# Sixteen more experts of two token tiles as three fp32r products

## What was changed

Experts 16 to 31 of tiles 2 and 3 become three fp32r products as well. The rounded `ue` of those experts goes to a buffer of its own, its rest to three places: `ue_lo_b`, `ue_lo_c`, and `ue` itself for the last three pairs. ScalarE casts, GpSimd subtracts for eight of the sixteen pairs (three as before, five new) and for the weights of experts 16 to 31, and VectorE subtracts for the last three pairs, one each in rounds 12, 13 and 14. What VectorE and ScalarE did for tile 4 alone goes away.

```diff
+        ue_lo_c = nc.alloc_sbuf_tensor_at("ue_lo_c", [128, 4, D], F32R, offset=dense_base + 4 * 2 * SPLIT_E * D)
+        ue_hi_b = sb("ue_hi_b", [128, EX - SPLIT_E, D], F32R)
+        ue_lo_b = sb("ue_lo_b", [128, 6, D], F32R)
 ...
 # GpSimd
+            for n in range(LATE_OWN):                     # LATE_OWN = 5
+                c = SPLIT_E // 2 + n
+                pool.wait_ge(ue_top, c + 1)
+                pool.wait_ge(ue_dve, n + 1)
+                nc.gpsimd.tensor_tensor(pair_lo(c), up_part(ue, c), pair_hi(c).bitcast(F32),
+                                        ALU.subtract).then_inc(ue_pool, 1)
+            for i in range(SPLIT_FROM * FIRST, len(rounds)):
+                n = i - SPLIT_FROM * FIRST + 1
+                pool.wait_ge(w_top_b, n)
+                pool.wait_ge(w_rest, n)
+                nc.gpsimd.tensor_tensor(weighted(sil_r, i, 1), weighted(sil, i, 1), w_hi_of(i, 1).bitcast(F32),
+                                        ALU.subtract).then_inc(w_rest_b, 1)
 # ScalarE
+            for c in range(SPLIT_E // 2, EX // 2):
+                nc.scalar.copy(pair_hi(c), up_part(ue, c)).then_inc(ue_top, 1)
 ...
-                nc.scalar.copy(of_round(w_hi(j), i), weighted(sil, i)).then_inc(w_top, 1)
-                if j == TILES - 1:
-                    nc.scalar.copy(of_round(w_end, i), weighted_end(sil, i)).then_inc(w_end_top, 1)
-                if j == TILES - 2:
-                    for c in range(2 * (i - n_end + FIRST), 2 * (i - n_end + FIRST) + 2):
-                        nc.scalar.copy(up_part(ue_hi_end, c), up_part(ue[:, SPLIT_E:EX, :], c)).then_inc(end_top, 1)
+                nc.scalar.copy(w_hi_of(i, 0), weighted(sil, i, 0)).then_inc(w_top, 1)
+                nc.scalar.copy(w_hi_of(i, 1), weighted(sil, i, 1)).then_inc(w_top_b, 1)
 # VectorE, in the loop over rounds
-                if j == TILES - 1:
-                    dve.wait_ge(w_end_top, i - n_end + 1)
-                    chain(nc.vector.tensor_tensor(weighted_end(sil_r, i), weighted_end(sil, i),
-                                                  of_round(w_end.bitcast(F32), i), ALU.subtract), w_end_rest)
 ...
-                if i == len(rounds) - 1:
-                    for c in range((EX - SPLIT_E) // 2):
 ...
-                        chain(nc.vector.tensor_tensor(up_part(ue_end[:, SPLIT_E:EX, :], c), up_part(ue[:, SPLIT_E:EX, :], c),
-                                                      up_part(ue_hi_end.bitcast(F32), c), ALU.subtract), end_rest)
+                if 12 <= i < 15:
+                    c = EX // 2 - 15 + i
+                    dve.wait_ge(pe_out, 2)
+                    dve.wait_ge(ue_top, c + 1)
+                    chain(nc.vector.tensor_tensor(pair_lo(c), up_part(ue, c), pair_hi(c).bitcast(F32),
+                                                  ALU.subtract), end_rest)
 # TensorE, experts(j, lo, hi, n_g)
-                    if j < SPLIT_FROM or e >= SPLIT_E:
+                    if j < SPLIT_FROM:
                         last = mm(acc, sil[:, e, own], ue[:, e, :], start=False, stop=(e == EX - 1))
                         continue
+                    if e == SPLIT_E:
+                        pe.wait_ge(w_rest_b, n_g - SPLIT_FROM * FIRST)
+                        if j == SPLIT_FROM:
+                            pe.wait_ge(ue_pool, POOL_PARTS + LATE_OWN)
+                    if j == SPLIT_FROM and e == EX - 6:
+                        pe.wait_ge(end_rest, 3)
+                    top_u, rest_u = pair_hi(e // 2)[:, e % 2, :], pair_lo(e // 2)[:, e % 2, :]
+                    mm(acc, w_hi(j)[:, e, :], top_u, start=False, stop=False)
+                    mm(acc, w_hi(j)[:, e, :], rest_u, start=False, stop=False)
+                    last = mm(acc, sil_r[:, e, own], top_u, start=False, stop=(e == EX - 1))
 ...
-    nc = _bacc.Bacc("TRN2", target_bir_lowering=False, num_devices=1)
+    nc = _bacc.Bacc("TRN2", target_bir_lowering=False, num_devices=1, dynamic_dma_scratch_size=1024)
```

More of the change, by code:

```diff
@@ L59 @@
 POOL_PARTS = 3
+LATE_OWN = 5
 EPS = 1e-5
@@ L177, in vit_tower @@
         ue_lo = nc.alloc_sbuf_tensor_at("ue_lo", [128, SPLIT_E, D], F32R, offset=dense_base + 4 * SPLIT_E * D)
-        w_end = nc.alloc_sbuf_tensor_at("w_end", [128, EX - SPLIT_E, Q * valid(TILES - 1)], F32R, offset=dense_base + 4 * 2 * SPLIT_E * D)
+        ue_lo_c = nc.alloc_sbuf_tensor_at("ue_lo_c", [128, 4, D], F32R, offset=dense_base + 4 * 2 * SPLIT_E * D)
+        ue_hi_b = sb("ue_hi_b", [128, EX - SPLIT_E, D], F32R)
+        ue_lo_b = sb("ue_lo_b", [128, 6, D], F32R)
         ue_end = nc.alloc_sbuf_tensor_at("ue_end", [128, EX, D], F32R, offset=ue_base)
@@ L184, in w_hi, with pair_hi, pair_lo @@
             at_j = (j - SPLIT_FROM) % 2 * 128
-            return sil_r[:, 0:SPLIT_E, at_j:at_j + Q * valid(j)]
+            return sil_r[:, :, at_j:at_j + Q * valid(j)]
+        def pair_hi(c):
+            return (ue_hi, ue_hi_b)[c // 8][:, 2 * (c % 8):2 * (c % 8) + 2, :]
+        def pair_lo(c):
+            if c < 8:
+                return ue_lo[:, 2 * c:2 * c + 2, :]
+            if c < 11:
+                return ue_lo_b[:, 2 * (c - 8):2 * (c - 8) + 2, :]
+            if c < 8 + LATE_OWN:
+                return ue_lo_c[:, 2 * (c - 11):2 * (c - 11) + 2, :]
+            return ue_end[:, 2 * c:2 * c + 2, :]
         def of_round(tile, i):
@@ L190, in of_round, with weighted, w_hi_of @@
             return tile.rearrange("p e (q t) -> p e q t", q=Q)[:, :, :, t0:t0 + w]
-        def weighted(tile, i):
+        def weighted(tile, i, half):
             j = rounds[i][0]
[L195 to L202, removed]
+            return of_round(tile[:, half * SPLIT_E:(half + 1) * SPLIT_E, j * 128:j * 128 + Q * valid(j)], i)
+        def w_hi_of(i, half):
+            return of_round(w_hi(rounds[i][0])[:, half * SPLIT_E:(half + 1) * SPLIT_E, :], i)
         def up_part(tile, c):
@@ L310, in vit_tower @@
         lg_ready, lg_exp, slots_ready = sem("lg_ready"), sem("lg_exp"), sem("slots_ready")
-        end_top, end_rest, w_end_top, w_end_rest, pe_part = (
-            sem("end_top"), sem("end_rest"), sem("w_end_top"), sem("w_end_rest"), sem("pe_part"))
+        end_rest, w_top_b, w_rest_b = sem("end_rest"), sem("w_top_b"), sem("w_rest_b")
         ue_top, ue_pool, ue_dve, w_top, w_rest = (
@@ L925, in weighted_rest @@
                 dve.wait_ge(w_top, i - SPLIT_FROM * FIRST + 1)
-                chain(nc.vector.tensor_tensor(weighted(sil_r, i), weighted(sil, i),
-                                              of_round(w_hi(rounds[i][0]).bitcast(F32), i), ALU.subtract), w_rest)
+                chain(nc.vector.tensor_tensor(weighted(sil_r, i, 0), weighted(sil, i, 0),
+                                              w_hi_of(i, 0).bitcast(F32), ALU.subtract), w_rest)
             def up_rest(c):
@@ L1251, in experts @@
                     pe.wait_ge(ue_dve, -(-hi // 2) - POOL_PARTS)
-                if j == TILES - 1 and lo == SPLIT_E:
-                    pe.wait_ge(w_end_rest, len(rounds) - n_end)
                 for e in range(lo, hi):
[L1255 to L1262, removed]
-                    if j < SPLIT_FROM or e >= SPLIT_E:
+                    if j < SPLIT_FROM:
                         last = mm(acc, sil[:, e, own], ue[:, e, :], start=False, stop=(e == EX - 1))
                         continue
-                    mm(acc, w_hi(j)[:, e, :], ue_hi[:, e, :], start=False, stop=False)
-                    mm(acc, w_hi(j)[:, e, :], ue_lo[:, e, :], start=False, stop=False)
-                    mm(acc, sil_r[:, e, own], ue_hi[:, e, :], start=False, stop=False)
+                    if e == SPLIT_E:
[8 more added lines that the diff above has]
+                    last = mm(acc, sil_r[:, e, own], top_u, start=False, stop=(e == EX - 1))
                 if hi == EX:
                     last.then_inc(pe_out, 1)
-                elif j == TILES - 2 and lo > 0:
-                    last.then_inc(pe_part, 1)
             def one_hot(n):
```

## What the kernel has to compute

```python
de = down_embed[indices]
ue = up_embed[indices]
ew = einsum('btd,bthkd->bthk', hidden, de)
ew = silu(ew) * softmax(scores)
experts_states = einsum('bthk,bthkd->btd', ew, ue)
return mlp + experts_states
```

## The kernel as it stood

| | before |
|---|---|
| median of 3 runs | 252.03 us (250.37 to 252.23) |
| span of the profiled execution | 248.4 us |
| PE busy | 224.1 us (90%) |
| VectorE (DVE) busy | 186.2 us (75%) |
| ScalarE (ACT) busy | 80.4 us (32%) |
| GpSimd (POOL) busy | 64.5 us (26%) |
| PE busy, 170 to 240 us of the span | 70.0 us |
| chain that ended last | PE 49%, DVE 42%, issue 3%, ACT 2% |

### One profiled run, no edit

How to read it: one execution, slowest core, us unless ns; L and a number is a source line. 1 busy time by engine, 2 the same in 40 slices (tenths; PEclk the granted TensorE clock), 3 DMA queues, 4 the chain that set the end, 5 groups by cost and what they waited for, 6 DMA issues and landing times.

```text
span 248.4 us, 5749 instructions
## 1 busy us (share of the span) xinstructions
PE 224.1 (90%) x2372; PEld 196.9 (79%) x2372; DVE 186.2 (75%) x478; ACT 80.4 (32%) x150; POOL 64.5 (26%) x78
## 2 busy tenths in 40 slices
PE   0897977589887999999999999989999999999995
PEld 0797655478764699999998999868878889888895
DVE  0928379777887449999989999988999888865710
ACT  3801108253466452424234643640000122512000
POOL 5004209114334796416153450050000000000000
DMA  7980000050001318261125340300000000000000
GB/s 243 389 286 3 0 0 1 3 169 23 22 20 39 93 42 269 75 203 51 45 60 194 90 166 3 93 8 3 0 24 0 3 21 3 3 21 3 1 21 16
DMA packets 14810, 16.80 MB, mean 68 GB/s; under 512 B 848, under 2 KB 13248, under 8 KB 14784
## 3 DMA queue, kind: packets, MB, share of 16 engines
q1 hardware_dynamic: 13776, 15.44, 19.4%
q10 hardware_dynamic: 1008, 0.99, 1.3%
HBM read 15.22 MB, written 1.21 MB: 66 GB/s over the span
## 4 chain that ended last, share of the span: by engine, by line
PE 49%; DVE 42%; issue 3%; ACT 2%; ACTq 1%; POOL 1%; DVEq 0%
PE ps L1264 18%; DVE topi L798 5%; PE ps L993 4%; DVE top L795 4%; PE ps L1068 3%; PE ps L1289 3%; PE ps L1266 3%; DVE big L661 3%; PE ps L1267 2%; PE ps L1268 2%; DVE pick L835 2%; PE ps L1235 2%; DVE big L943 2%; PE ps L1141 2%; PE ps L1018 2%
## 5 line engine op out<-in xcount | busy, mean ns | idle before, releaser
L1264 PE MATMUL ps<-ue,big 128*128 128x256 f32 x192 | 44.5, 385 | 1.1 <-DVE big L943 1.1
L1264 PEld LDWEIGHTS ps<-ue,big 128*128 128x128 f32 x192 | 35.5, 190 | 6.3 <-issue 1.5
L1209 PE MATMUL ps<-hn_hi,de_hi 128*128 128x296 f32 x128 | 38.8, 303 | 0.5 <-DVE actT L850 0.5
L1209 PE MATMUL ps<-hn_lo,de_hi 128*128 128x296 f32 x128 | 38.5, 301 | 0.0
L1209 PE MATMUL ps<-hn_hi,de_lo 128*128 128x296 f32 x128 | 38.3, 299 | 0.0
L572 ACT ACTIVATE big<-ps 128x592 f32<-128x592 f32 x32 | 21.1, 665 | 39.7 <-PE ps L1209 39.7
L943 DVE TENSOR_TENSOR big<-ps,big 128x1024 f32<-128x1024 f32 (+1 forms) x19 | 22.7, 1197 | 4.9 <-PE ps L1289 3.4
L1209 PEld LDWEIGHTS ps<-hn_hi,de_hi 128*128 128x128 f32 x128 | 24.1, 188 | 2.4 <-issue 1.3
L1209 PEld LDWEIGHTS ps<-hn_hi,de_lo 128*128 128x128 f32 x128 | 24.2, 189 | 0.0
L1209 PEld LDWEIGHTS ps<-hn_lo,de_hi 128*128 128x128 f32 x128 | 24.1, 188 | 0.0
L589 ACT CAST sil_r<-big 128x512 fp32r<-128x512 f32 (+1 forms) x11 | 6.6, 600 | 52.9 <-DVE big L943 52.9
(11 more groups left out here) (153 smaller groups left out, 484.4 us busy)
## 6 DMA issues: line engine op xcount, KB each, us to landing
de<-in_down_t SPq DMA_DIRECT2D x16, 256.0 KB, 2.9
ue<-in_up_e SPq DMA_DIRECT2D x4, 1024.0 KB, 5.8
big<-in_patches SPq DMA_DIRECT2D x6, 296.0 KB, 5.0
big<-in_w_tok ACTq DMA_DIRECT2D x6, 128.0 KB, 5.2
big<-in_w_qkv SPq DMA_DIRECT2D x1, 768.0 KB, 8.4
h_scratch<-big SPq DMA_DIRECT2D x5, 111.0 KB
downT<-in_wdown_t SPq DMA_DIRECT2D x1, 512.0 KB, 8.6
slots<-in_gate_t SPq DMA_DIRECT2D x1, 512.0 KB, 3.9
```

What stands on the lines that cost most here:

```text
L1209: last = mm(ps[:, dense_bank(e) + a, 0:HALF], half[:, (e // 2) % SPLITS, k, own], src[:, k, a * HALF:(a + 1) * HALF], start=(n == 0), stop ...
L1264: last = mm(acc, sil[:, e, own], ue[:, e, :], start=False, stop=(e == EX - 1))
```

## A guess before measuring

TensorE was taken to bound the stretch. The wait before expert 26 ends tile three 2.3 us later, tile four gives back 1.2 us: net +1.0 us, 253.0 us, 8 times in 10 between 250.8 and 255.0.

## Timing with the edit

Run time went up by 2.2%.

The changed kernel takes 256.59 us as a median of four runs (255.02 to 257.67), the kernel before 251.20 us beside it (249.73 to 252.23): a ratio of 1.0219, 95% interval 1.0157 to 1.0282. It is slower by 2.2%, where no clear change was forecast.

What follows compares the result with a forecast made beforehand.

Steps and rivals of the forecast that it cites:

- The saving: TensorE, tiles three and four: 32 expert products as fp32r save 0.61 us per eight experts, 2.4 us together if nothing waits.
- The place of the wait: Tile three: TensorE waits before expert 26 for all three new VectorE subtractions, some 3.4 us.
- TensorE's arrival there: Tile three: TensorE, now faster, starts round 15 at 211.6 and stands before expert 26 at about 212.9 us.
- The step that failed: VectorE, rounds 12 to 14: one 0.69 us subtraction more in each, the third ending at about 216.3 us.
- idle and early enough for its consumers: GpSimd and ScalarE, idle ahead of those products, take their new casts and subtractions early enough; no time was added.
- its way to a slower end: GpSimd's subtractions stretch VectorE's rounds 12 to 14 by a sixth: 2.2 us more wait, 255.2 us; over 1% slower 0.26.
- The work taken from VectorE for the last tile: VectorE's eight subtractions at the end, taken out, were hidden behind TensorE and give nothing.

## Looking back

### Why the prediction was wrong

The kernel was forecast at 253.0 us, within 250.8 to 255.0 and most likely within 1%; it took 256.59 us, 2.2% more than the kernel before. The main cause is VectorE's lateness at the gate before expert 26 of the third tile, where TensorE waits for the last of VectorE's three new subtractions: TensorE stood there for 6.3 us, forecast at 3.4, and lost half its clock (1.3 us) on top, against the 2.4 us that the cheaper products save. Some 3.0 us of the wait came from GpSimd's new subtractions, which held VectorE's operations up.

Point by point:

- The saving, 0.61 us per eight experts and 2.4 us in all, was right. TensorE's rounds in the third tile take 3.62 us after the change. With GpSimd's subtractions held back, VectorE's three moved to rounds 15 to 17 and a stand-in in place of their results in the third tile, TensorE did the same products without the wait, and the kernel took 247.50 us, 2.3 us below the kernel before.
- The place of the wait was right: before expert 26, for the last of VectorE's three new subtractions. So was TensorE's arrival there: 212.9 us forecast, 215.2 us measured in an execution that was 2.1 us late already at round 12.
- The step that failed is the one that had VectorE's third subtraction end at about 216.3 us, for a wait of some 3.4 us. It took every VectorE operation at its old duration and put GpSimd's work beside it at nothing. But GpSimd's new subtractions ran into VectorE's slot building of rounds 10 and 11, and into the weights of round 12: where GpSimd had started first, a VectorE operation with both inputs in SBUF took 1.75 instead of 0.69 us, 1.36 instead of 0.29 us, 0.93 instead of 0.19 us. The subtraction ended at 221.5 us, 219.4 without the 2.1 us of lateness. With GpSimd held back until the slots were built, at the same work, the wait was 3.3 us, next to the forecast's 3.4. GpSimd was called idle and early enough for its consumers. It had no work from 170 us on before the change, and TensorE never waited for it after; what the forecast's sum left out is whom it keeps waiting. (ScalarE, called idle too, had 12 us of work from 170 to 240 us; nothing here hung on it.)
- The forecast named this mechanism as its way to a slower end, with the wrong size and place: GpSimd would stretch VectorE's rounds 12 to 14 by a sixth, 2.2 us, where it was 3.0 us of wait and fell mostly in rounds 10 and 11. It was priced at 255.2 us, and an end slower by over 1% got a chance of only 0.26.
- Missing from the sum was the second charge of the wait. The granted clock fell from 1.00 to 0.50 in it (1.2 instead of 2.4 GHz), and the six experts behind it took 3.55 instead of 2.21 us. With the wait filled by 50 products whose result nobody reads, the clock stayed at 1.00, and the kernel took 1.52% instead of 2.19% more than before. Even a wait of the forecast size loses the clock: with GpSimd held back it was 3.3 us, and the clock behind it was 0.50. An estimate from these: the forecast's own wait would have given about 254.3 us (1.3 us on top of the 253.0), inside the range; it took GpSimd's part as well to leave it.
- The two misses close the sum: 1.0 us forecast above the kernel before, 2.9 us more wait and 1.3 us of clock make 5.2 us; 5.4 us were measured.
- The work taken from VectorE for the last tile, eight subtractions, was said to give nothing; TensorE's last part, from the last tile's opening product to the end, is 15.6 us before and 15.5 us after.

What the three subtractions cost by their place, and GpSimd's share, were measured apart, with the gate moved to the fourth tile: 1.8 us of wait with the three in rounds 12 to 14 and GpSimd held back, 2.9 us with the three in rounds 15 to 17 and GpSimd free, 4.7 us with both causes, none with neither. The gate alone was not it: moved away, the wait only turned up 4.7 us long before the fourth tile, and the kernel still took 1.8% more than before.

Open is the first fall of the clock, near 80 us, which some executions of other versions had too and which cost 2.4 us (249.86 against 247.50 us in the kernel without the wait): no run here looked for what brings it on. Open is also a right kernel that keeps the 2.3 us: the one that measured them used the stand-in.

### What to carry to other kernels

Before work goes to an idle GpSimd, ask which VectorE operations will run beside it. Here those with both inputs in SBUF were held until its end (0.69 became 1.76 us); one that reads PSUM on one side wasn't (1.23 us). Start GpSimd on an event after which VectorE has only such work, or has slack. A VectorE that already needs 3.65 us of a round has no room beside a TensorE sped up to 3.62 us: each new operation ahead of a gate comes back as a wait, and a wait has to be priced with the clock that it loses.

### What the runs showed of the hardware

- A GpSimd subtraction of 128x512 elements (1.27 us) held VectorE's `tensor_tensor` and `scalar_tensor_tensor` with two SBUF inputs up until its own end: 0.69 became 1.76 us for the one, 0.19 became 0.93 us for the other. Where VectorE's began first, GpSimd's grew from 1.27 to 1.57 and 1.59 us and VectorE's kept its 0.68 us. A VectorE operation with one input in PSUM kept its 1.23 us beside it.
- Short waits cost TensorE its clock. With a wait of 1.8 us it fell in 9 of 10 executions, by their mean clock of 0.993, though TensorE had been busy from 180 us to the wait at 217 us; with a wait of 2.9 us the mean was below 1 in 7 of 10, and the profiled one shows the fall there. In the profiled executions it then stayed at half for some 3 to 6 us of work.
- Products whose result nobody reads (50 of them in 6.2 us of a 6.3 us wait) kept the clock at 1.00 in four of four executions.
